# Six of thirty-two embedding lookups by one-hot products instead of gathers, and no fills between the gathers

**Trace summary.** The page is one execution under the profiler, slowest core; times in us unless marked ns, Lnnn a source line. Parts: engine busy times, 40 slices in busy tenths (PEclk is TensorE's granted clock), DMA queues, the critical chain, the costliest instruction groups (busy, mean ns, idle before and its releaser), DMA issues.

```text
span 93.0 us, 1170 instructions; the slowest of 8 cores (89.3 to 93.0 us)
## 1 busy us (share of the span) xinstructions
PE 61.1 (66%) x252; PEld 30.3 (33%) x252; DVE 52.3 (56%) x77; ACT 46.8 (50%) x347; POOL 68.7 (74%) x98
## 2 busy tenths in 40 slices
PE   0000015386097968399999766998779959897781
PEld 0000002230023512278523222432264244491570
DVE  0000001030607294995299999999997996987011
ACT  0500011130024114396099999999789589781430
POOL 2487778989989898998989007999999999991000
PEclk9999999999999999855559999999995799999999
DMA  0469999999999999401010000000000000000000
GB/s 10 86 186 362 339 286 316 319 332 367 303 294 315 319 302 289 101 18 28 14 33 17 14 0 0 4 4 0 0 0 0 0 0 4 0 7 0 0 0 0
DMA packets 4793, 10.85 MB, mean 117 GB/s; under 512 B 1713, under 2 KB 2354, under 8 KB 4786
## 3 DMA queue, kind: packets, MB, share of 16 engines
q1 hardware_dynamic: 2930, 9.72, 32.2%
q0 software_dynamic: 1024, 1.05, 5.3%
q10 hardware_dynamic: 832, 0.01, 0.5%
HBM read 10.78 MB, written 0.00 MB: 116 GB/s over the span
## 4 chain that ended last, share of the span: by engine, by line
ACT 33%; PE 20%; issue 20%; DMA 9%; another core or an unknown queue 8%; DVE 7%; POOL 1%; DVEq 0%; ACTq 0%
ACT prod L410 28%; PE left L304 9%; DMA rows<-in_tbl,ids_sb 7%; DVE prod L354 5%; PE left L282 4%; ACT x_stat L401 3%; DMA ids_sb<-in_ids 3%; PE left L327 2%; PE turned L262 2%; PE turned L318 2%; DVE z L367 1%; POOL rows L235 1%; ACT zT L397 1%; PE turned L335 1%
## 5 line engine op out<-in xcount | busy, mean ns | idle before, releaser
L354 DVE TENSOR_TENSOR prod<-left,rows 128x1024 f32<-128x1024 f32 (+3 forms) x36 | 37.2, 1040 | 30.1 <-issue 22.7
L304 PE MATMUL left<-w,x_stat 64*128 64x512 f32 (+4 forms) x174 | 45.5, 617 | 7.7 <-issue 3.8
L410 ACT ACTIVATE prod<-prod 128x64 f32<-128x64 f32 x160 | 38.6, 246 | 5.2 <-issue 2.7
L235 POOL DMA_INDIRECT rows<-in_tbl,ids_sb x32 | 30.5, 954 | 8.0 <-issue 6.1
L247 POOL TENSOR_TENSOR prod<-prod 128x384 f32<-128x384 f32 (+5 forms) x38 | 26.4, 716 | 6.6 <-DVE prod L354 5.1
L410 ACT ACTIVATION_READ_ACCUMULATOR prod<-prod 128x1 f32 x160 | 30.4, 190 | 0.0
L304 PEld LDWEIGHTS left<-w,x_stat 64*128 64x128 f32 x174 | 20.4, 234 | 23.9 <-issue 12.4
L262 PE MATMUL turned<-ident,rows 128*128 128x128 f32 x16 | 6.5, 409 | 18.1 <-issue 17.8
L367 DVE TENSOR_REDUCE z<-prod 128x12 f32<-128x192 f32 (+9 forms) x36 | 17.5, 491 | 1.4 <-POOL prod L247 1.4
L401 ACT COPY x_stat<-turned 128x128 f32<-128x128 f32 x16 | 4.1, 258 | 27.5 <-PE turned L262 12.0
L262 PEld LDWEIGHTS turned<-ident,rows 128*128 128x128 f32 x16 | 2.6, 163 | 29.3 <-issue 23.6
(11 more groups left out here) (16 smaller groups left out, 8.1 us busy)
## 6 DMA issues: line engine op xcount, KB each, us to landing
w<-in_W SPq DMA_DIRECT2D x8, 736.0 KB
w<-in_W SPq DMA_DIRECT2D x2, 704.0 KB
w<-in_W_top SPq DMA_DIRECT2D x1, 1024.0 KB
rows<-in_tbl,ids_sb POOLq DMA_INDIRECT x32
w<-in_W_top SPq DMA_DIRECT2D x1, 512.0 KB
w<-in_W SPq DMA_DIRECT2D x1, 448.0 KB
w<-in_W SPq DMA_DIRECT2D x1, 192.0 KB
b<-in_b_top ACTq DMA_DIRECT2D x1, 2.0 KB, 2.2
```

The source lines that it names most:

```text
L235: nc.gpsimd.indirect_dma_start(rows[:, f, :], None, tables[f][:, :], bass.IndirectOffsetOnAxis(ap=ids_sb[:, f:f + 1], axis=0),).then_inc(f ...
L304: last = nc.tensor.matmul(left[:, s % RING, bank, k:k + count, :].rearrange("p n e -> p (n e)"), x, w[at, DIM * place:DIM * (place + count ...
L354: nc.vector.tensor_tensor(out.rearrange("p h n e -> p h (n e)"), factor.rearrange("p h n e -> p h (n e)"), fields.unsqueeze(1).broadcast_t ...
L410: last = nc.scalar.activation(terms, terms, ACT.Copy, accum_out=z[:, col:col + 1])
```

**Timings so far.**

| | us |
|---|---|
| time, median of 3 runs (range) | 94.01 (93.67 to 95.17) |
| the profiled execution: its own time | 94.81 |
| its span on the slowest core (all cores: 89.3 to 93.0) | 93.0 |
| TensorE busy (matmuls) | 61.1 (66%) |
| VectorE busy | 52.3 (56%) |
| ScalarE busy | 46.8 (50%) |
| GpSimd busy | 68.7 (74%) |
| GpSimd: 32 indirect DMA | 30.5 |
| GpSimd: 22 fills | 11.1 |
| DMA: 10.85 MB, engines full (windows) | about 10 to 35 |

**Task.**

```python
# e: (1024, 32, 64), one row of each of 32 tables; the tables of fields 26 to 31 have 1000 rows each
e = jnp.stack([tbl_0[ids[:, 0]], tbl_1[ids[:, 1]], ..., tbl_31[ids[:, 31]]], axis=1)
idx_i, idx_j = np.triu_indices(32, k=1)               # 496 pairs i < j
left = jnp.einsum('bpd,pde->bpe', e[:, idx_i, :], W)  # W: (496, 64, 64)
z = jnp.sum(left * e[:, idx_j, :], axis=-1)
h = jnp.concatenate([z, dense_ctx], axis=1)           # 496 + 16 features
h = jnp.maximum(h @ W_top1 + b_top1, 0.0)             # 512 -> 512
h = jnp.maximum(h @ W_top2 + b_top2, 0.0)             # 512 -> 256
y = h @ W_top3
```

**Patch.** The rows of fields 26 to 31 no longer come by gather. Their six tables (1000 x 64, 256 KB each) are loaded whole into SBUF, ahead of the weights on SyncE's queue, with eight table rows on each of 125 partitions. TensorE spreads a field's 128 indices over 125 partitions (a product with the identity); VectorE compares them with the numbers of the table rows, which gives eight one-hot matrices of 125 x 128; TensorE sums eight products of a one-hot matrix with 125 rows of the table in PSUM, and ScalarE copies two fields at a time to `rows`. All six fields are picked ahead of the first step. GpSimd issues the remaining 26 gathers with no fill between them, and no longer waits for all the gathers before its first fold.

```diff
--- before.py
+++ after.py
@@ -24,7 +24,10 @@
 BLOCKS = FIELDS // 2
 assert ROWS == PART and FEATURES == KT * PART
 
-PAUSED, PAUSE = 22, 470
+PICKED = 6
+CHUNK, CHUNKS = 8, 125
+SPLIT = 112
+HOT_RING = 3
 RING = 3
 PROD_RING = 8
 MOVED_BLOCK = 8
@@ -37,6 +40,9 @@
 GATHER_BOUND = 6
 TURN_AHEAD = 2
 Z_LAG = 6
+
+
+FIRST_PICKED = FIELDS - PICKED
 
 
 def act_share(block):
@@ -161,7 +167,12 @@
         def sem(name):
             return ctx.enter_context(nc.semaphore(name))
 
+        assert all(tables[f].shape[0] == CHUNK * CHUNKS for f in range(FIRST_PICKED, FIELDS))
         ids_sb = sb("ids_sb", [PART, FIELDS], INT32)
+        ids_f = sb("ids_f", [PART, PICKED])
+        numbers = sb("numbers", [PART, CHUNK])
+        whole = sb("whole", [PART, PICKED, CHUNK, DIM])
+        hot = sb("hot", [PART, HOT_RING, CHUNK, ROWS])
         rows = sb("rows", [PART, FIELDS, DIM])
 
         x_stat = sb("x_stat", [PART, BLOCKS, ROWS])
@@ -179,7 +190,6 @@
         b2 = sb("b2", [PART, O2])
         ident = sb("ident", [PART, PART])
         y_sb = sb("y_sb", [1, ROWS])
-        pause = sb("pause", [PART, PAUSED, PAUSE])
 
         left = ps("left", [PART, RING, 2, BANK_PAIRS, DIM])
         turned = ps("turned", [PART, TURN_BANKS, BANK // ROWS, ROWS])
@@ -190,8 +200,14 @@
         y_bank = TILE_USE[0] % TURN_BANKS
         y_acc = turned[0:1, 1 - y_bank, 0, :]
 
-        ids_in = sem("ids_in")
-        fields_in = [sem(f"fields_in{m}") for m in range(BLOCKS)]
+        banks = left[:, :, :, :, :].rearrange("p r h n e -> p (r h) (n e)")
+        spread = [banks[0:CHUNKS, 4, :], banks[0:CHUNKS, 5, :], turned[0:CHUNKS, 0, :, :].rearrange("p n b -> p (n b)")]
+        found = [banks[:, k, 0:2 * DIM] for k in (2, 3, 4)]
+
+        ids_in, ids_cast, numbers_made = sem("ids_in"), sem("ids_cast"), sem("numbers_made")
+        whole_in = [sem(f"whole_in{n}") for n in range(PICKED)]
+        spread_ready, hot_made, found_ready, picked = sem("spread_ready"), sem("hot_made"), sem("found_ready"), sem("picked")
+        fields_in = [sem(f"fields_in{m}") for m in range(FIRST_PICKED // 2)]
         w_in = [sem(f"w_in{n}") for n in range(len(W_LOADS))]
         w1_in, w2_in, w3_in = sem("w1_in"), sem("w2_in"), sem("w3_in")
         dense_in, b1_in, b2_in = sem("dense_in"), sem("b1_in"), sem("b2_in")
@@ -213,6 +229,10 @@
         @block.sync
         def _(sp):
             sp.dma_start(ids_sb[:, :], ids).then_inc(ids_in, 16)
+            for n in range(PICKED):
+                table = tables[FIELDS - 1 - n].rearrange("(r q) d -> r q d", q=CHUNK)
+                sp.dma_start(whole[0:SPLIT, n, :, :], table[0:SPLIT, :, :]).then_inc(whole_in[n], 16)
+                sp.dma_start(whole[SPLIT:CHUNKS, n, :, :], table[SPLIT:CHUNKS, :, :]).then_inc(whole_in[n], 16)
             for n, (first, end) in enumerate(W_LOADS):
                 cols = slice(DIM * first, DIM * end)
                 sp.dma_start(w[:, cols], W[:, cols]).then_inc(w_in[n], 16)
@@ -228,16 +248,14 @@
             pool.wait_ge(ident_zeroed, 1)
             nc.gpsimd.affine_select(out=ident[:, :], in_=ident[:, :], compare_op=ALU.not_equal, fill=1.0,
                                     base=0, pattern=[[-1, PART]], channel_multiplier=1).then_inc(ident_made, 1)
+            nc.gpsimd.iota(numbers[:, :], pattern=[[1, CHUNK]], base=0, channel_multiplier=CHUNK,
+                           allow_small_or_imprecise_dtypes=True).then_inc(numbers_made, 1)
             pool.wait_ge(ids_in, 16)
-            for f in reversed(range(FIELDS)):
-                if f < PAUSED:
-                    nc.gpsimd.memset(pause[:, f, :], 0.0)
+            for f in reversed(range(FIRST_PICKED)):
                 nc.gpsimd.indirect_dma_start(
                     rows[:, f, :], None, tables[f][:, :],
                     bass.IndirectOffsetOnAxis(ap=ids_sb[:, f:f + 1], axis=0),
                 ).then_inc(fields_in[f // 2], 16)
-            for m in range(BLOCKS):
-                pool.wait_ge(fields_in[m], 32)
             for s in FOLDS:
                 pool.wait_ge(prod_ready, s + 1)
                 terms = prod[:, s % PROD_RING, :, STEPS[s].act:STEPS[s].count, :]
@@ -257,7 +275,10 @@
 
             def turn_fields(m, u):
 
-                pe.wait_ge(fields_in[m], 32)
+                if 2 * m >= FIRST_PICKED:
+                    pe.wait_ge(picked, BLOCKS - m)
+                else:
+                    pe.wait_ge(fields_in[m], 32)
                 free_bank(u)
                 nc.tensor.transpose(turned[:, u % TURN_BANKS, 0, :],
                                     rows[:, 2 * m:2 * m + 2, :].rearrange("p f d -> p (f d)"),
@@ -285,6 +306,18 @@
                         last.then_inc(h1_ready, 1)
 
             pe.wait_ge(ident_made, 1)
+            pe.wait_ge(ids_cast, 1)
+            for n in range(PICKED):
+                nc.tensor.matmul(spread[n // 2][:, ROWS * (n % 2):ROWS * (n % 2) + ROWS],
+                                 ids_f[:, PICKED - 1 - n:PICKED - n].broadcast_to([PART, CHUNKS]), ident[:, :], start=True, stop=True).then_inc(spread_ready, 1)
+            for n in range(PICKED):
+                pe.wait_ge(hot_made, n + 1)
+                pe.wait_ge(whole_in[n], 32)
+                at = DIM * (1 - n % 2)
+                for q in range(CHUNK):
+                    last = nc.tensor.matmul(found[n // 2][:, at:at + DIM], hot[0:CHUNKS, n % HOT_RING, q, :], whole[0:CHUNKS, n, q, :],
+                                            start=(q == 0), stop=(q == CHUNK - 1), skip_group_check=True)
+                last.then_inc(found_ready, 1)
             loads_seen = set()
             for s, step in enumerate(STEPS):
                 if s >= RING:
@@ -366,6 +399,18 @@
                 terms = prod[:, s % PROD_RING, :, step.act:step.count, 0:FOLD_WIDTHS[-1] if step.fold else DIM]
                 nc.vector.tensor_reduce(out, terms, AXIS.X, ALU.add).then_inc(dve_summed, 1)
 
+            dve.wait_ge(ids_in, 16)
+            nc.vector.tensor_copy(ids_f[:, :], ids_sb[:, FIRST_PICKED:FIELDS]).then_inc(ids_cast, 1)
+            dve.wait_ge(numbers_made, 1)
+            for n in range(PICKED):
+                dve.wait_ge(spread_ready, n // 2 * 2 + 2)
+                if n >= HOT_RING:
+                    dve.wait_ge(found_ready, n - HOT_RING + 1)
+                nc.vector.tensor_tensor(hot[0:CHUNKS, n % HOT_RING, :, :],
+                                        spread[n // 2][:, ROWS * (n % 2):ROWS * (n % 2) + ROWS].unsqueeze(1).broadcast_to([CHUNKS, CHUNK, ROWS]),
+                                        numbers[0:CHUNKS, :].unsqueeze(2).broadcast_to([CHUNKS, CHUNK, ROWS]),
+                                        ALU.is_equal).then_inc(hot_made, 1)
+
             summed = 0
             for s in range(NSTEPS):
                 multiply(s)
@@ -409,6 +454,11 @@
                         col = step.column(bank, k)
                         last = nc.scalar.activation(terms, terms, ACT.Copy, accum_out=z[:, col:col + 1])
                 last.then_inc(act_summed, 1)
+
+            for n in range(0, PICKED, 2):
+                f = FIELDS - 2 - n
+                act.wait_ge(found_ready, n + 2)
+                nc.scalar.copy(rows[:, f:f + 2, :].rearrange("p f d -> p (f d)"), found[n // 2]).then_inc(picked, 1)
 
             done = 0
             for s in range(NSTEPS):
```

**Estimate beforehand.** The prediction took gathers to hold the first nine product steps, and VectorE with ScalarE to set the pace from about 46 us, untouched. Block 8 starting 4 us earlier gave 94.0 - 4 = 90 us, range 86.5 to 93.8.

**After the run.** The kernel now needs 26.3% more time.

The changed kernel took 119.3 us (median of 4 runs, 118.6 to 120.6) against 94.5 us (93.7 to 95.2) for the kernel before: 1.263 times as long, with an interval of 1.247 to 1.278. The forecast was 90.0 us, in a range of 86.5 to 93.8. Medians in this document are over all runs; ratios and their intervals are over the runs in the chip's faster state alone.

The account below looks back on a forecast made before the run.

Parts of the forecast that it names:

- The step that failed: First nine product steps: field 16 gathered tenth, issued at 14.51 instead of 24.23 us, blocks 12 to 8 ready; 4 us off.
- a gather lands 9 to 10 us after its issue: First nine product steps: gathered rows arrive that late while the weight loads fill the DMA engines, holding the steps.
- block 8 begins at 35.08 us: Kernel before: start of block 8, forecast to move to near 31 us, which is 4 us off the path.
- The one-hot stage was to cost TensorE 9 to 10 us, with the first step near 16 us: Before the first step: 96 passes beginning near 6 us; first step about a microsecond later than before.
- A pass was priced at 0.1 us: One-hot stage: some 0.1 us a pass, taken from 24 passes of twice the columns in 2.94 us.
- My strongest case against the forecast: One-hot passes start late behind tables, at half clock or twice the price; step 0 near 25 us, 98 us; slower chance 0.15.
- The steps were then to run at TensorE's own pace, some 15 us for the first eight: After the one-hot stage: TensorE with its transposes and copies sets the pace; block 8 begins near 31 us.
- The weights were to come 4 to 5 us later, but to be far ahead: Weight loads: 1.5 MB of tables delay them by 4 to 5 us, but they were far ahead.

**Why the prediction was wrong.**

**The main cause of the loss is the removal of the fills.** GpSimd's gathers then follow each other every 1.21 us. On cores 0 to 3 that holds up the signals from TensorE to the other engines until some microseconds after the last gather was issued (33.8 us on the slowest core, where the signals came at 41.2 us). Shown both ways: taking only the fills out of the kernel before made it 112.3 us instead of 94.9, and putting only the fills back into the changed kernel made it 97.6 us (one run) instead of 119.3. A distance of 1.35 us between gathers still left 114.9 us, one of 1.50 us gave 99.2 us.

Where the time sits, by three cores (us from the start of the span; block 15 is the first that TensorE turns, block 8 the eighth):

| | before, slowest core (1) | changed, slowest core (3) | changed, fastest core (6) |
|---|---|---|---|
| copy of block 15 starts | 12.59 | 49.90 | 18.03 |
| from there to the copy of block 8 | 21.86 | 11.61 | 7.84 |
| from there to the end | 58.55 | 55.79 | 58.43 |
| span | 93.00 | 117.30 | 84.30 |

The slowest core lost 37.3 us before its first step and won 13.0 back behind it: +24.3, which is the difference of the spans.

**The step that failed: with the fills gone and six fields off the queue, field 16 is gathered in tenth place, so blocks 12 to 8 are there when TensorE wants them, and 4 us come off the path.** I took the fill for a plain delay of GpSimd, and priced its removal by the place in the queue alone. The gathers did come as early as I said (the tenth started at 14.36 us). On cores 4 to 7 there is a gain: with only the fills removed they ended at 84.4 to 86.2 us instead of 89.3 to 89.9, of which 1.7 to 2.7 us were won by the copy of block 8.

But on cores 0 to 3 a gather costs more than its 0.94 us on GpSimd. The numbers fit a backlog in which each gather takes 1.40 to 1.47 us: in the changed kernel 26 gathers from 3.27 us on make 41.2 at 1.46 us each, when core 3's signals came. With only the fills removed there are 32 gathers; with each core's own figure from the changed kernel the sums are 48.6, 50.2, 48.3 and 49.8 us for cores 0 to 3, and the copy of block 8, which ended the hold, started at 48.26, 49.45, 47.86 and 49.72. These were not used to find the figures. The backlog stays a fit: no row shows it. On core 3 TensorE ran its first 52 passes unbroken, to 17.3 us, and from then on advanced one pass at a time.

The rows of the kernel before held a sign of it, and I misread them. These are rows of its slowest core, 1:

```profile
20.29 1.65 PE L304 MATMUL left<-w,x_stat 64*128 64x384 f32 x4 [0.35 <-ACT x_stat L401]
21.87 0.47 PE L262 MATMUL turned<-ident,rows 128*128 128x128 f32 x1
...
24.00 0.96 DVE L354 TENSOR_TENSOR prod<-left,rows 128x768 f32<-128x768 f32 x1 [3.53 <-issue]
```

The product of block 12, which needs no newly gathered rows, starts 2.1 us after TensorE's records of that step end (21.94 us), and the block turned by 22.34 us is copied at 25.47, after "remote". On the other seven cores these two distances are under 0.1 us, so this is no slack of the trace, as I had taken it ahead of the prediction, but fits the same hold, small. Two terms were read from this core: that a gather lands 9 to 10 us after its issue (on cores 4 to 7 of the kernel before the median is 6.4 to 6.7 us), and that block 8 begins at 35.08 us (it is copied at 34.45 us there and at 31.46 to 32.18 on the others). Why only one core showed it while the first ten gathers ran 1.21 us apart on all, and how deep a backlog must be to hold signals, is not shown.

I cannot say what in the chip is held up, or why only on cores 0 to 3; no row names it (the waits are put down to "remote", an unknown releaser, or "issue", no visible cause). It needs neither the one-hot stage (112.3 us without it), nor the tables (with the products reading a preset tile instead: 119.2 us), nor full DMA engines (with the weights held back until the one-hot stage was over: 120.7 us, and the engines 13% busy during the hold). The Trainium skill, "NOTIFIC — the notification-queue block", section 7.1, describes a path of event records that may make an engine wait when it fills. No run here shows whether that is the place. Every run here was recorded while it ran (each has the spans of all cores), so none shows whether the hold stands without recording either.

**The one-hot stage was to cost TensorE 9 to 10 us, with the first step near 16 us.** Half right. A pass was priced at 0.1 us from passes late in the kernel. It takes 0.112 us on core 6, where all six fields take from 6.07 to 17.84 us, and 0.2135 on core 7, where they take 20.7 us. These are rows of the changed kernel, cores 6 and 7:

```profile
8.72 9.12 PE L318 MATMUL left<-whole,hot 125*128 125x64 f32 x80 [0.45 <-DMA whole<-in_tbl]
...
6.13 20.71 PE L318 MATMUL left<-whole,hot 125*128 125x64 f32 x96
```

Where no core was held, most cores are of the slow kind (seven of eight with the gathers 1.50 us apart), and the slowest core counts. That is the main reason why the kernel with gathers 1.50 us apart, with no long hold left, still takes 1.042 times as long as the kernel before (1.028 to 1.057). My strongest case against the forecast had this (passes at half the clock or at twice my price, 98 us), and the two kernels with the hold nearly gone took 97.6 and 99.2 us. As the whole of the risk it was far too small.

**The steps were then to run at TensorE's own pace, some 15 us for the first eight.** Better than that: 11.6 us on core 3 and 7.8 us on core 6, with no wait for rows. In the kernel before they took 21.9 us on core 1 and 16.4 to 21.3 on the others, where TensorE waited for gathered rows up to 2.9 us at a time.

**The weights were to come 4 to 5 us later, but to be far ahead.** Right as far as the runs show: on core 6 of the changed kernel no wait is put down to a load of the weights, and even with their loads held back until the one-hot stage was over, at 43 to 47 us on cores 0 to 3, the time rose by only 1.4 us, to 120.7.

**What to carry to other kernels.**

A filler on an idle engine can be a pacing device: before pricing its removal as time won, time a version with the filler halved and look at every core's span, not the slowest core's page alone. Where one die falls behind, and engines wait on "remote" or "issue" while DMA and data are fine, suspect the rate at which an engine issues small indirect transfers; here 1.50 us between gathers of 128 rows was nearly enough and 1.35 was not. Where an engine starts well after the records of the work that it needs have ended, compare that distance on the other cores before calling it a late transfer: here it was 2 to 3 us on one core and under 0.1 on seven. And price a matmul pass for a place early in the kernel by early rows: here the same pass took twice as long on cores where TensorE had not sped up.

**What the runs showed of the hardware.**

- A burst of gathers at 1.21 us holds up TensorE's signals on cores 0 to 3 and on none of cores 4 to 7, in each of the five kernels with gathers at 1.21 or 1.35 us. In the changed kernel ScalarE waited 37.3 us for one signal on core 3 and 9.3 us for the same one on core 7.
- The granted clock column reads 1.00 for the one-hot stage on both core 6 and core 7 (6 to 27 us), yet the same pass takes 0.112 us on one and 0.2135 on the other. The ratio, 1.9, is close to that of the two levels, 2.4 and 1.2 GHz. The record of a block's transpose points the same way: 0.47 us on core 7 at 28.35 us, where the column reads 1.00, and 0.47 us on core 6 at 35.38 us, where it reads 0.50, but 0.33 us on core 6 at 18.95, again at 1.00. So core 7 was probably at the lower level while the column read 1.00. The Trainium skill, "TensorE: Matmul & The Clock Gate", Part 1, warns that the trace's clock events are unreliable on trn2; these rows agree.
- The slow pace can last: core 7 kept it through 20.7 us of unbroken passes, while core 6 took 2.20 us for its first 16 passes, against 3.4 us at the slow pace, and kept the fast one from there to the end of the stage.
